# Attention with group norm on eight cores: V's weights rounded sooner, two residuals on GpSimd, PROJ's squares in parts, a q unit in two parts

## The edit

- The sum of V's squares is added over the partitions between two groups of the first k unit's matmuls, and its factor is made ahead of the last `h_low`; V's high part is rounded ahead of the first q and k results.
- The residuals of V's weights and of the other k columns go from VectorE (one instruction each) to GpSimd (a scaling in place, then three subtractions), after the first key difference. The first exponential waits for both.
- PROJ's weights are squared in three parts, at s = 0, 2 and 4; their sum is added at s = 8, as a unit of its own.
- The first row of maxima is turned into a bank of `o_ps` and copied by ScalarE; the nine filling products ahead of it are gone.
- One q unit (slot 0 before, 2 now) is multiplied in two parts, in the periods of s = 0 and s = 2. V's units have other slots: five lie ahead of the scores, where there were six.
- The first four score tiles each wait for the unit that last held their bank, and no longer all for the last unit.

```diff
-    WARM_TURN = 9
-    AUX += [(NT, "max_turn", 0)]
-    AUX += [(s, "v", i) for i, s in enumerate((2, 4, 6, 7, 10, 11, 20, 22, 24, 32, 40, 48, 56, 62, 64, 70))]
-    AUX += [(s, "qk", QK_BEFORE + i) for i, s in enumerate((-2, 0, 14, 16, 30, 38, 46, 54))]
+    AUX += [(s, "v", i) for i, s in enumerate((4, 6, 8, 10, 12, 18, 20, 22, 24, 32, 40, 48, 56, 62, 64, 70))]
+    AUX += [(s, "qk", QK_BEFORE + i) for i, s in enumerate((-2, 2, 14, 16, 30, 38, 46, 54))]
+    AUX += [(NT, "proj", 0)]
-    V_LOW_SLOT = 0
+    SQUARE_SLOTS = (0, 2, 4)
+    PARTED_UNIT = ("qk", 2 * NH + 1)
...
+        first_row = o_ps[0][0:FIRST_SHIFT + 1, :]
+        LOWS_BY_DVE, LOWS_BY_POOL = (FIRST_Q, FIRST_K, OTHER_Q, ALL_PROJ), (ALL_V, OTHER_K)
...
 TensorE
+            def wait_low(n):
+                if n in LOWS_BY_POOL:
+                    pe.wait_ge(wlo_pool, CT * (LOWS_BY_POOL.index(n) + 1))
+                else:
+                    pe.wait_ge(wlo_ready, LOWS_BY_DVE.index(n) + 1)
...
                     first_terms(first_unit, piece, HI, HI, True, False)
-                    pe.wait_ge(wlo_ready, piece + 1)
+                    if piece == FIRST_K:
+                        w_all_sum(V)
+                    wait_low(piece)
                     first_terms(first_unit, piece, LO, HI, False, False)
...
-                elif kind == "max_turn":
-                    keep_warm(WARM_TURN)
-                    pe.wait_ge(max_ready, 1)
-                    for q in range(QT):
-                        mm = nc.tensor.matmul(bank[0:FIRST_SHIFT + 1, q * P:(q + 1) * P], first_neg[:, q, :], ident[:], start=True, stop=True)
+                elif kind == "proj":
+                    pe.wait_ge(wsum_done, PROJ + CT)
+                    for t in range(CT):
+                        mm = nc.tensor.matmul(bank[:, 0:1], ones[:], w_sum[:, PROJ + t:PROJ + t + 1], start=(t == 0), stop=(t == CT - 1))
...
+            def begin_parted_unit():
+
+                n = AUX_NUMBER[PARTED_UNIT]
+                pe.wait_ge(aux_free, free_before(n))
+                qk_terms(aux_bank(n), PARTED_UNIT[1], [(t, HI, h) for t in range(CT) for h in (HI, LO)], True, False)
...
+            def first_row_turn():
+                pe.wait_ge(max_ready, 1)
+                for q in range(QT):
+                    mm = nc.tensor.matmul(first_row[:, q * P:(q + 1) * P], first_neg[:, q, :], ident[:], start=True, stop=True)
+                mm.then_inc(first_turned, 1)
...
-                if g == 0:
-                    pe.wait_ge(aux_free, LAST_OTHER + 1)
+                if g < SCORES:
+                    pe.wait_ge(aux_free, max(n + 1 for n in range(LAST_OTHER + 1) if BANK_OF[n] == ("score", g)))
...
-            w_all_sum(V)
             for s in range(FIRST_PERIOD, FIRST + STEPS, 2):
-                if s == 0:
-                    w_all_sum(PROJ)
...
+                if s == 0:
+                    begin_parted_unit()
                 for kind, i in AUX_IN_PERIOD.get(s, []):
                     aux(kind, i)
+                    if kind == "proj":
+                        first_row_turn()
 ScalarE
+            def proj_square(t):
+                st, _hi, unused_yet = mats[PROJ]
+                act.wait_ge(w_loaded[PROJ], 16)
+                nc.scalar.activation(unused_yet[:, t, :].bitcast(BF16), st[:, t, :], ACT.Square, accum_out=w_sum[:, PROJ + t:PROJ + t + 1])\
+                    .then_inc(wsum_done, 1)
...
+                if g == 0:
+                    act.wait_ge(wlo_pool, CT * len(LOWS_BY_POOL))
...
             w_square(V)
+            w_high(ALL_V)
             for kind, i in AUX_IN_PERIOD[BEFORE]:
                 if (kind, i) in HIGHS:
                     aux_high(kind, i)
-                if (kind, i) == ("qk", NH - 1):
-                    w_square(PROJ)
-            w_high(ALL_V)
...
+                if s in SQUARE_SLOTS:
+                    proj_square(SQUARE_SLOTS.index(s))
+                if s == NT + 2:
+                    first_row_copy()
 VectorE
-            for t in range(CT):
+            for t in range(CT - 1):
                 h_low(t)
             score_factors(pair_power)
+            w_power(V)
+            h_low(CT - 1)
             w_low(OTHER_Q)
-            w_low(OTHER_K)
...
-                if (kind, i) == ("qk", 1):
-                    w_power(V)
-            dve.wait_ge(dve_step, w_power(PROJ))
...
-                if s == V_LOW_SLOT:
-                    w_low(ALL_V)
 GpSimd
+            def w_low(n, heads_above):
+                i, t, o = W_LOWS[n]
+                st, hi, lo = mats[i]
+                pool.wait_ge(whi_ready, n + 1)
+                pool.wait_ge(const_done, rows_ready(heads_above))
+
+                nc.gpsimd.tensor_scalar(st[:, t, o], st[:, t, o], w_down[:, i:i + 1], 1.0, ALU.mult, ALU.mult).then_inc(const_step, 1)
+                pool.wait_ge(const_step, 4 + LOWS_BY_POOL.index(n))
+                for tile in range(CT):
+                    nc.gpsimd.tensor_tensor(lo[:, tile, o], st[:, tile, o], hi[:, tile, o], ALU.subtract).then_inc(wlo_pool, 1)
+
+            pool.wait_ge(hlo_dve, CT)
+            rows_above(1)
+            pool.wait_ge(kdiff_ready, 1)
+            w_low(LOWS_BY_POOL[0], 1)
+            pool.wait_ge(wlo_pool, CT)
+            for u in range(2, HEADS):
                 rows_above(u)
+            w_low(LOWS_BY_POOL[1], HEADS - 1)
```

More of the change, by code:

```diff
@@ L91, in groupnorm_attention_kernel @@
     FIRST_VALUES = (FIRST + LAG) // 2
-    LAST_OTHER = max(n for n, (slot, kind, i) in enumerate(AUX) if slot < FIRST - 2)
+    LAST_OTHER = max(n for n, (slot, kind, i) in enumerate(AUX) if slot < FIRST)
     BANK_OF = []
@@ L97, in groupnorm_attention_kernel @@
         elif n <= LAST_OTHER:
-            BANK_OF.append(("score", n % SCORES))
+            BANK_OF.append(("score", SCORES // 2 if n == LAST_OTHER else n % SCORES))
         elif slot >= STEPS:
@@ L101, in groupnorm_attention_kernel @@
         else:
-            late = slot >= 2 * FIRST_VALUES or (kind, i) == ("qk", 2 * QK_BEFORE - 1)
-            BANK_OF.append(("o", ((slot // 2 - FIRST_VALUES) // 4 + 1) % 2 if slot >= 2 * FIRST_VALUES else int(late)))
+            BANK_OF.append(("o", ((slot // 2 - FIRST_VALUES) // 4 + 1) % 2 if slot >= 2 * FIRST_VALUES else int(slot == FIRST + 2)))
     def halves_before(n):
@@ L187, in groupnorm_attention_kernel @@
         wp_st = sb("wp_st", [P, CT, C], F32)
-        w_sum = sb("w_sum", [P, 4], F32)
+        w_sum = sb("w_sum", [P, 3 + CT], F32)
         ones = sb("ones", [P, P], F32)
@@ L242, in groupnorm_attention_kernel @@
         sm_ps = [ps(f"sm_ps{i}") for i in range(RING)]
-        w_all = [sm_ps[0][:, 0:1], sm_ps[1][:, 0:1], o_ps[0][:, 0:1], o_ps[0][:, 0:1]]
+        w_all = [sm_ps[0][:, 0:1], sm_ps[1][:, 0:1], o_ps[0][:, 0:1]]
+        first_row = o_ps[0][0:FIRST_SHIFT + 1, :]
         last_turn_ps = sm_ps
@@ L279, in groupnorm_attention_kernel @@
         wlo_ready = sem("wlo_ready")
+        wlo_pool = sem("wlo_pool")
         h_ready = sem("h_ready")
@@ L292, in groupnorm_attention_kernel @@
         max_ready = sem("max_ready")
+        first_turned = sem("first_turned")
+        first_row_ready = sem("first_row_ready")
         row_turned = sem("row_turned")
@@ L460, in w_all_sum @@
                 pe.wait_ge(wsum_done, i + 1)
-                if i == PROJ:
-                    pe.wait_ge(w_scaled, V + 1)
                 nc.tensor.matmul(w_all[i], ones[:], w_sum[:, i:i + 1], start=True, stop=True).then_inc(wall_done, 1)
@@ L480, in aux @@
                         pe.wait_ge(whi_ready, PIECE_OF_UNIT[i] + 1)
-                    qk_terms(bank, i, [(t, HI, h) for t in range(CT) for h in (HI, LO)], True, False)
+                    if (kind, i) != PARTED_UNIT:
+                        qk_terms(bank, i, [(t, HI, h) for t in range(CT) for h in (HI, LO)], True, False)
                     if i in PIECE_OF_UNIT:
-                        pe.wait_ge(wlo_ready, PIECE_OF_UNIT[i] + 1)
+                        wait_low(PIECE_OF_UNIT[i])
                     mm = qk_terms(bank, i, [(t, LO, HI) for t in range(CT)], False, True)
@@ L486, in aux @@
                     if i == 0:
-                        pe.wait_ge(wlo_ready, ALL_V + 1)
+                        wait_low(ALL_V)
                     part, mt = divmod(i, NT)
@@ L543, in open_scores @@
                     pe.wait_ge(asm_done[0], 16 * HEAD_DMAS[0])
-                    pe.wait_ge(aux_free, AUX_NUMBER["max_turn", 0] + 1)
+                    pe.wait_ge(first_row_ready, 1)
                 elif mt == 0:
                     pe.wait_ge(row_done, 16 * (g // NT))
-                if g == 0:
-                    pe.wait_ge(aux_free, LAST_OTHER + 1)
+                if g < SCORES:
+                    pe.wait_ge(aux_free, max(n + 1 for n in range(LAST_OTHER + 1) if BANK_OF[n] == ("score", g)))
                 if g >= SCORES:
@@ L596, in first_shares @@
                 if (half, t) == (0, 0):
-                    pe.wait_ge(wlo_ready, ALL_PROJ + 1)
```

(36 more changed lines are left out.)

## The program it belongs to

```python
def _L0_conv_ref(x, w_qkv, w_proj, b_proj):          # x: (8, 384, 32, 32) float32
    B, C, H, W = x.shape
    N = H * W                                        # 1024 tokens
    nh, hd = (NUM_HEADS, HEAD_DIM)                   # 8 heads of 48
    tokens = x.reshape(B, C, N).transpose(0, 2, 1)
    qkv = tokens @ w_qkv.T
    qkv = qkv.reshape(B, N, 3, nh, hd).transpose(2, 0, 3, 1, 4)
    q, k, v = (qkv[0], qkv[1], qkv[2])
    attn = jnp.einsum('bhnd,bhmd->bhnm', q, k) * SCALE
    attn = jax.nn.softmax(attn, axis=-1)
    out = jnp.einsum('bhnm,bhmd->bhnd', attn, v)
    out = out.transpose(0, 2, 1, 3).reshape(B, N, C)
    out = out @ w_proj.T + b_proj
    return out.transpose(0, 2, 1).reshape(B, C, H, W)

x = x + _L0_conv_ref(_gn(x), w_qkv, w_proj, b_proj)  # _gn: group norm, 32 groups
```

## Where the time went without the edit

| what | value |
|---|---|
| device time, median of 3 runs | 196.25 us (195.94 to 196.39) |
| profiled execution, its own time | 195.04 us |
| profiled execution, span of the slowest core | 193.2 us (cores: 191.4 to 193.2) |
| PE (TensorE matmul) busy | 174.1 us, 90% of the span |
| DVE (VectorE) busy | 151.4 us, 78% |
| ACT (ScalarE) busy | 130.6 us, 68% |
| POOL (GpSimd) busy | 123.7 us, 64% |

### Profiler output for the unedited kernel

How to read it: one execution, slowest core, us unless ns; L and a number is a source line. 1 busy time by engine, 2 the same in 40 slices (tenths; PEclk the granted TensorE clock), 3 DMA queues, 4 the chain that set the end, 5 groups by cost and what they waited for, 6 DMA issues and landing times. The chain is left out here.

```text
span 193.2 us, 4854 instructions; the slowest of 8 cores (191.4 to 193.2 us)
## 1 busy us (share of the span) xinstructions
PE 174.1 (90%) x1832; PEld 92.8 (48%) x1832; DVE 151.4 (78%) x353; ACT 130.6 (68%) x210; POOL 123.7 (64%) x131
## 2 busy tenths in 40 slices
PE   0049997999999999999999999999999999999993
PEld 0046442663265454546466555454445545545641
DVE  3369989564777778779878889898899998986354
ACT  2039485345777787878688788889899989673310
POOL 7000069402267829693969599899999999999200
PEclk9999999699999999999999999999999999999998
DMA  5892004442020101020101010010010000000025
GB/s 155 240 313 107 0 18 107 140 106 63 5 61 26 39 24 41 10 59 25 40 25 38 24 43 4 26 39 2 23 42 4 0 3 2 4 0 3 2 109 217
DMA packets 6655, 10.55 MB, mean 55 GB/s; under 512 B 1512, under 2 KB 2664, under 8 KB 6632
## 3 DMA queue, kind: packets, MB, share of 16 engines
q1 hardware_dynamic: 6632, 10.25, 17.9%
HBM read 3.93 MB, written 1.57 MB: 29 GB/s over the span
## 5 line engine op out<-in xcount | busy, mean ns | idle before, releaser
L1074 POOL TENSOR_TENSOR p_lo<-p_f 128x512 f16<-128x512 f32 x71 | 88.8, 1261 | 33.9 <-ACT p_f L701 33.4
L701 ACT ACTIVATE p_f<-score_ps 128x1024 f32<-128x1024 f32 x64 | 65.3, 1020 | 3.7 <-PE score_ps L558 3.7
L862 DVE CUSTOM_DVE_ANT_0 pair_max<-sm_ps,excess 128x512 bf16<-128x512 f32 x64 | 44.1, 689 | 9.6 <-ACT excess L724 8.8
L724 ACT ACTIVATE excess<-sm_ps 128x512 f32<-128x512 f32 x64 | 38.3, 598 | 18.5 <-PE sm_ps L524 16.6
L876 DVE TENSOR_TENSOR p_lo<-p_f 128x512 f16<-128x512 f32 x57 | 49.7, 873 | 0.7 <-ACT p_f L701 0.7
L576 PEld LDWEIGHTS o_ps<-v_sb,p_f 128*128 128x128 bf16 x512 | 37.3, 97 | 15.2 <-issue 10.3
L576 PE MATMUL o_ps<-v_sb,p_f 128*128 128x97 f16 x512 | 44.4, 205 | 0.0
L578 PE MATMUL o_ps<-v_sb,p_lo 128*128 128x49 f16 x512 | 42.7, 185 | 0.0
L558 PE MATMUL score_ps<-qk,kx 48*128 48x512 f16 x128 | 38.7, 381 | 0.0
L552 PE MATMUL score_ps<-qx,kx 112*128 112x512 f16 (+1 forms) x128 | 38.1, 379 | 0.4 <-DVE v_sb L832 0.4
L578 PEld LDWEIGHTS o_ps<-v_sb,p_lo 128*128 128x128 f16 x512 | 37.1, 96 | 0.8
(11 more groups left out here) (144 smaller groups left out, 273.8 us busy)
## 6 DMA issues: line engine op xcount, KB each, us to landing
p_f<-w_qkv_t SPq DMA_DIRECT2D x3, 576.0 KB, 9.7
x_res<-x SPq DMA_DIRECT2D x6, 256.0 KB, 6.7
out<-x_res SPq DMA_DIRECT2D x6, 256.0 KB, 2.1
qk<-qk SPq DMA_DIRECT2D x12, 96.0 KB, 2.3
qx<-qk SPq DMA_DIRECT2D x11, 96.0 KB, 2.2
kx<-qk SPq DMA_DIRECT2D x11, 96.0 KB, 2.3
wp_st<-w_proj_t SPq DMA_DIRECT2D x1, 576.0 KB, 10.9
qx<-qk SPq DMA_DIRECT2D x5, 64.0 KB, 2.0
```

What stands on the lines that cost most here:

```text
L701: nc.scalar.activation(p_f[:, r:r + 2, :].rearrange("p r n -> p (r n)"), score_all[:, b * HALF:(b + 2) * HALF], ACT.Exp, scale=SCALE)\
L724: nc.scalar.activation(excess[:, k % 2, :], sm_ps[0][:], ACT.Relu).then_inc(excess_ready, 1)
L862: nc.vector.tensor_tensor_reduce(pair_max[:, k % 2, :], sm_ps[1][:], excess[:, k % 2, :], 1.0, LEAST, ALU.add, ALU.max, max_row[:, n % 2, ...
L1074: nc.gpsimd.tensor_tensor(p_lo[:, r, :], p_f[:, r, :], p_hi[:, r, :], ALU.subtract).then_inc(plo_pool, 1)
```

## Timing with the edit

The edit saved 1.4% of the run time.

The changed kernel takes 192.77 us (median of 6, 192.31 to 193.70); the kernel before, run beside it, 196.38 us. The medians differ by 3.6 us; the ratio over the counted executions is 0.9856, 95% interval 0.9821 to 0.9890, which is 2.8 us (2.2 to 3.5). In the profiled executions the median core went from 192.3 to 190.0 us and the slowest from 193.2 to 191.0 us.

A forecast was written before the change was run, and what follows sets the result against it. TensorE sets the end from the first score tile at 44.08 us, so its earlier start counts. Removing 1.4 + 0.4 + 1.7 + 0.5 = 4.0 us, less 1.0 given back, leaves 3.0: 193.2 us, range 191.7 to 195.2.

The forecast's parts named there:

- The waits: Ahead of the first score tile: TensorE idles 1.38 us on a maximum and 0.36 us before the scores, both removed.
- GpSimd in time: After the key difference: GpSimd finishes V's residual until about 33 us or sooner, near where the first v unit wants it.
- The clock: After the idle on the maximum: granted clock 0.87 and 0.71 over two 4 us stretches, about 1.7 us of work lost.
- The filling products: Ahead of the scores: nine products take 0.68 us of TensorE, of which some 0.5 us goes.
- The v unit that "only changes its place": The v unit moved behind the scores only changes its place; no gain or loss counted for it.
- Given back: About 1.0 us lost: smaller waits in the chunk-to-maximum loop, PROJ's three squares on ScalarE in it, h's later last residual.

## Looking back

### Why the prediction had the right size, and where its steps failed

The prediction said 193.2 us, 3.0 us less: 1.4 us for a wait on the first maximum, 0.4 us for a wait ahead of the scores, 1.7 us for a clock fall and 0.5 us for nine filling products, less 1.0 us given back. Measured were 192.77 us, a ratio of 0.9856 (0.9821 to 0.9890), so the kernel is faster, by less than 2%. That the total came so close is partly luck. Without the clock the prediction's terms make 1.3 us, where cores whose clock held gained 2.45 us; for the clock it had 1.7 us, where 0.4 to 1.2 us are left. The errors cancel.

The main cause is the one it named. Ahead of the scores TensorE waited for VectorE, which made V's residual before it made the first maximum, and after such waits the clock fell on some cores. From the first maximum chunk to the first score tile TensorE took 13.91 us before and 11.90 us after, and 15.26 us before where the clock fell. With V's residual alone put back on VectorE a wait of 1.25 us returned, the stretch took 13.23 us, 17.03 us where the clock fell, and the kernel was at 1.0049 of before (0.9992 to 1.0106): without this part nothing of the gain is left. But it is not enough alone. With only V's residual on GpSimd and V's sooner rounding the stretch took 13.30 us, 0.6 of the 2.0 us, and the time was 0.9943 of before (0.9894 to 0.9992). A further part is the q unit in two pieces: with it whole the changed kernel's stretch took 12.77 us.

- **The waits (1.4 and 0.4 us): right in size; how the change removes them is shown only in part.** They are now 0.25 and 0 us. But the move to GpSimd does it only with the sooner rounding: with the move alone TensorE waited 1.2 us for GpSimd instead, and the time stayed (1.0037, 0.9979 to 1.0094). The 0.36 us ahead of the scores stayed in the kernel before with both of V's parts alone, so another part of the change took it; which one is not shown.
- **GpSimd in time: right.** The estimate was about 33 us or sooner; it was done at 33.17 us, and the first v unit wanted it at 33.73 us. The subtraction took 2.65 us and the scaling 1.23 us, where VectorE did both in one instruction of 1.41 us. The Trainium skill's GPSIMD Engine Reference, section Key points, calls VectorE structurally about twice as fast for elementwise work. Here the factor differs with the work: the same subtraction of 512 columns took 1.04 us on GpSimd and 0.67 us on VectorE (the first of each in the kernel before), a factor of 1.6, and the whole residual, in two passes against one instruction, 3.88 against 1.41 us, a factor of 2.8.
- **The clock (1.7 us): mis-sized, as if it fell always.** The 1.7 us were worked out from the granted clock of one core that fell; there the fall cost 1.35 us of the stretch (15.26 - 13.91). It came in 19 of 136 core executions, and the time is that of the slowest of eight cores. Executions of the kernel before with a fall on some core took 196.14 us in the median (11 of them), those without 195.23 us (6): about 0.9 us or more.
- **The filling products (0.5 us): wrong.** Taken out of the kernel before alone, they left the stretch at 13.90 us: TensorE then waited for the next maximum instead, 0.35 us at one chunk. What they would cost in the changed kernel is not shown.
- **The v unit that "only changes its place": wrong, to the good.** Ahead of the scores it costs 0.54 us (12.44 against 11.90 us with it put back); behind them it fills a wait on a maximum, and that part got only about 0.13 us longer. Below: the chunk it filled, before (core 5) and, with the unit ahead of it, after (core 1):

```profile
51.25 0.60 PE L552 MATMUL score_ps<-qx,kx 113*128 113x512 f16 x2
...
52.55 0.39 PE L524 MATMUL sm_ps<-qk,qx 48*128 48x512 f16 x1 [0.17 <-DVE max_row L862]
...
54.18 0.59 PE L552 MATMUL score_ps<-qx,kx 113*128 113x512 f16 x2
```

```profile
48.25 0.60 PE L576 MATMUL score_ps<-qx,kx 113*128 113x512 f16 x2
...
49.01 0.38 PE L542 MATMUL sm_ps<-qk,qx 48*128 48x512 f16 x1
...
50.63 0.59 PE L576 MATMUL score_ps<-qx,kx 113*128 113x512 f16 x2
```

The same period takes 2.93 us before and 2.38 us after.

- **Left out of the sum:** the parted q unit, and 0.58 us ahead of the first chunk (5.44 to 4.86 us), where the adding of V's and PROJ's squares left that place and a wait of up to 0.4 us on VectorE's results went. With the q unit whole, TensorE waited 0.73 and 0.52 us at the next chunk, the stretch took 12.77 us, the clock fell again, and the gain was lost (196.27 and 197.88 us, where before took 195.05 to 197.52 us beside it).
- **Given back (1.0 us): about right, but half of it for a reason not named.** The prediction named waits in the loop from a chunk to its maximum. A chunk's second matmul starts 0.22 us after its first where nothing holds it; in the changed kernel four start 0.08, 0.21, 0.42 and 0.21 us later than that (core 0; only 0.25 us of it is listed as idle time), and before, besides the long wait, two start 0.21 and 0.22 us later: some 0.5 us more. PROJ's sum takes 0.7 us of TensorE at s = 8, of which some 0.2 us stood elsewhere before: another 0.5 us, which the prediction did not name.

The clock's part is shown by kernels run side by side; here is the longest wait on a maximum or on V's residual ahead of the scores, and the core executions with a fall. In one session: the kernel before 1.38 us, 15 of 88; the change with V back on VectorE 1.25 us, 15 of 56; before with V on GpSimd but without the sooner rounding 1.2 us, 12 of 48; before with both of V's parts 0.57 us, none of 56. In another: before 4 of 48; the change with the q unit whole 0.73 us and 0.52 us soon after, 5 of 16; the change with a sixth v unit ahead of the scores 0.25 us, none of 32. The changed kernel, run apart from these: 0.25 us, none of 48. A long wait does not always bring a fall: on most cores the clock held after 1.38 us, and on one, in the kernel before without the nine products, after 2.20 us. The Trainium skill's page TensorE: Matmul & The Clock Gate, section What's actually happening, has a gate that sets TensorE's clock to 1.2 or 2.4 GHz by how busy it has been. The traces agree on the two levels: while the granted clock was 0.50, matmuls of 192 columns began 0.16 us apart, and 0.08 us apart at 1.00.

How much of the gain is falls and how much shorter stretches is not settled to better than this: on cores whose clock held, 0.58 and 2.01 us less ahead of the scores and 0.14 us more behind them make 2.45 us. The gain is 2.8 us by the ratio and 3.6 us between the medians, so 0.4 to 1.2 us are left for falls, where executions with and without them differ by 0.9 us. PROJ's squares in parts and the waits by bank were not tried alone.

### What to carry to other kernels

A wait on the critical engine has two prices, its own length and the clock that may fall after it, and on eight cores the second is paid whenever any one core pays it; look at every core's granted clock, not at the slowest alone. Work that goes to a slower engine may need its inputs sooner as well: here, without that, the wait just changed its owner. Before pricing work taken from the critical engine, ask what it would wait for next: in the kernel before nine products cost nothing, and a v unit was nearly free where it filled a wait.

### What the runs showed of the hardware that was not expected

After a single wait of 1.25 us the clock stayed at half for ten microseconds (0.50 from 34 to 44 us), so a fall can cost three times the wait (3.80 us); in the kernel before it was shorter, with matmuls of 192 columns 0.16 us apart from 34.96 to 38.27 us on one core. And the first q products ran at half rate on some cores while the granted clock showed 1.00: on core 0 of the changed kernel the first six matmuls began 0.43 us apart (17.78 to 20.34 us) in place of 0.22, and single ones lasted 634 ns in place of 379. View of the line that issues them (count, then min, median and max ns), and the stretch's granted clock:

```profile
L426 PE MATMUL score_ps<-h_hi,wqkv_hi x18: 379/379/634, 17.8 to 31.1; 128*128 128x512 f16 x18
```

```profile
18.00:20.00 2.00, 2.00 (x6) 0.65 (x5) 2.00 (x6) 2.00 (x4) 0.00 (x0) 1.00 0.00 0
```

The part from the first q product to the last group of them took 5.3 to 6.4 us on the cores before and 5.6 to 7.1 us after, a spread about as large as half the gain, which hides the gain on single cores.

VectorE's residual and GpSimd's adding of the bias also hold each other up in the kernel before. The three additions take 3.30 us where the residual is over before they begin or nearly so, and 4.38 us on core 5, where the residual (1.41 us) began first and ran 1.21 us beside them:

```profile
31.81 1.41 DVE L804 SCALAR_TENSOR_TENSOR wqkv_lo<-p_f,w_down,wqkv_hi 128x1152 f16<-128x1152 f32 x1
32.01 4.38 POOL L1054 TENSOR_SCALAR x_res<-x_res,bias_sb 128x1024 f32<-128x1024 f32 x3
```

Where GpSimd began first, in the kernel before without the nine products, the residual took 2.23 us and TensorE waited 2.20 us for the maximum. So the residual on VectorE could cost more than the 1.41 us that the prediction took for it; how often it did is not known.
